# State scan: products of state and C summed by accumulating fp32 transposes, y turned back once per batch and block

### What does this kernel compute?

```python
def step(h, inp):                       # scanned over the 512 tokens of a sequence
    x_t, dt_t, B_t, C_t = inp
    dA = jnp.exp(dt_t[:, :, None] * A[None])
    dBx = dt_t[:, :, None] * B_t[:, None, :] * x_t[:, :, None]
    h = h * dA + dBx
    y = jnp.einsum('bdn,bn->bd', h, C_t)
    return (h, y)
...
y = ys.transpose(1, 0, 2) + x_act * D
y = y * jax.nn.silu(z)
return jnp.einsum('bld,md->blm', y, out_proj_w)
```

### Which lines change?

The bank of a block now holds y with tokens on partitions. Each add is four 128-column transposes that accumulate in PSUM; the start with D times x becomes four matmuls with x as the stationary side. When a batch is done, ScalarE copies the bank to SBUF (`keep_y`, in the next batch's first state), TensorE turns it back (`turn_back`, in the second state) and VectorE gates it from PSUM (`gate`, moved from the first state to the second). After the last batch the same three follow one another.

```diff
+        yb = sb("sc_y", [P, BLK * SEQ])
...
+        def back(b, k):
+
+            return UB if b + 1 < BATCH or k == 0 else TB[k - 1]
...
+                def keep_y(b, k):
+
+                    act.wait_ge(out.sem, out.at((b + 1) * STEPS - (BLK - 1 - k)))
+                    if b > 0:
+                        act.wait_ge(y_turned.sem, y_turned.at((b - 1) * BLK + k + 1))
+                    act.activation(Y[k], ACC[k][:, :], ACT.Copy).then_inc(y_kept.sem, 1)
...
+                            if isinstance(n, int) and n == 0 and b > 0:
+                                keep_y(b - 1, k)
                             if isinstance(n, int) and n == 0 and b + 1 < BATCH:
                                 keep_drive(b + 1, k)
...
+                for k in range(BLK):
+                    keep_y(BATCH - 1, k)
...
                 def gate(b, k):
 
-                    dve.wait_ge(out.sem, out.at((b + 1) * STEPS - (BLK - 1 - k)))
-                    dve.tensor_tensor(xact[:, cut(k, b)], ACC[k][:, :], zgate[:, cut(k, b)], ALU.mult) \
+                    dve.wait_ge(y_turned.sem, y_turned.at(b * BLK + k + 1))
+                    dve.tensor_tensor(xact[:, cut(k, b)], back(b, k)[:, :], zgate[:, cut(k, b)], ALU.mult) \
                        .then_inc(gated.sem, 1)
...
                             if isinstance(n, int) and n == 0:
                                 if b + 1 < BATCH:
                                     make_drive(b + 1, k)
-                                if b > 0:
-                                    gate(b - 1, k)
...
                             dve.tensor_tensor_scan(H[v % 4], DA[v % 3], TB[v % 3][:, :], 0.0, ALU.mult, ALU.add) \
                                .then_inc(scanned.sem, 1)
+                            if isinstance(n, int) and n == 1 and b > 0:
+                                gate(b - 1, k)
...
                 def skip(b, k):
 
                     if b > 0:
-                        pe.wait_ge(gated.sem, gated.at((b - 1) * BLK + k + 1))
-                    pe.matmul(ACC[k][:, :], diag[:, k * P:(k + 1) * P], xact[:, cut(k, b)], start=True, stop=False)
+                        pe.wait_ge(y_kept.sem, y_kept.at((b - 1) * BLK + k + 1))
+                    lo = k * TOKENS + b * SEQ
+                    for i in range(TPB):
+                        pe.matmul(ACC[k][:, i * P:(i + 1) * P], xact[:, lo + i * P:lo + (i + 1) * P],
+                                  diag[:, k * P:(k + 1) * P], start=(i == 0), stop=False, skip_group_check=True)
 
                 def add(m, phase, k, last):
                     pe.wait_ge(used.sem, used.at(m * BLK + (k + 1)))
-                    pe.matmul(ACC[k][:, :], c.ident[:, :], H[(phase * BLK + k) % 4], start=False, stop=last) \
-                      .then_inc(out.sem, 1)
+                    h = H[(phase * BLK + k) % 4]
+                    for i in range(TPB):
+                        done = pe.matmul(ACC[k][:, i * P:(i + 1) * P], h[:, i * P:(i + 1) * P], c.ident[:, :],
+                                         is_transpose=True, start=False, stop=last and i == TPB - 1,
+                                         skip_group_check=True)
+                    done.then_inc(out.sem, 1)
+
+                def turn_back(b, k):
+
+                    pe.wait_ge(y_kept.sem, y_kept.at(b * BLK + k + 1))
+                    if b + 1 < BATCH and k > 0:
+                        pe.wait_ge(gated.sem, gated.at(b * BLK + k))
+                    elif b + 1 < BATCH:
+                        pe.wait_ge(drive_kept.sem, drive_kept.at(min(b + 3, BATCH) * BLK))
+                    elif k == 0:
+                        pe.wait_ge(gated.sem, gated.at(b * BLK))
+                        pe.wait_ge(scanned.sem, scanned.at(BATCH * STEPS))
+                    for i in range(TPB):
+                        last = pe.transpose(back(b, k)[:, i * P:(i + 1) * P], Y[k][:, i * P:(i + 1) * P], c.ident[:, :])
+                    last.then_inc(y_turned.sem, 1)
...
+                            if whole and n == 1 and b > 0:
+                                turn_back(b - 1, k)
...
+                for k in range(BLK):
+                    turn_back(BATCH - 1, k)
```

More of the change, by code:

```diff
@@ L501, in mamba_scan @@
     diag_made, gated = counter(c, "sc_diag"), counter(c, "sc_gated")
+    y_kept, y_turned = counter(c, "mb_proj"), counter(c, "mb_zproj")
     with ExitStack() as s:
@@ L517, in mamba_scan @@
         ACC, TB, UB = c.banks[0:4], c.banks[4:7], c.banks[7]
+        Y = [yb[:, k * SEQ:(k + 1) * SEQ] for k in range(BLK)]
         cut = lambda k, b: slice(k * TOKENS + b * SEQ, k * TOKENS + (b + 1) * SEQ)
+        def back(b, k):
+            return UB if b + 1 < BATCH or k == 0 else TB[k - 1]
         def states(eng, b, state):
@@ L645, in turn_drive @@
                         pe.wait_ge(drive_kept.sem, drive_kept.at(n))
+                    if b >= 3 and k == 0:
+                        pe.wait_ge(gated.sem, gated.at((b - 2) * BLK))
                     for i in range(TPB):
@@ L705, in mamba_scan @@
                      (drive, BATCH * BLK), (drive_turned, BATCH * BLK), (drive_kept, BATCH * BLK),
-                     (diag_made, BLK), (gated, BATCH * BLK)):
+                     (diag_made, BLK), (gated, BATCH * BLK), (y_kept, BATCH * BLK), (y_turned, BATCH * BLK)):
             q.counted(n)
```

### What did one profiled run look like?

How to read it: one execution, slowest core, us unless ns; L and a number is a source line. 1 busy time by engine, 2 the same in 40 slices (tenths; PEclk the granted TensorE clock), 3 DMA queues, 4 the chain that set the end, 5 groups by cost and what they waited for, 6 DMA issues and landing times. The chain is left out here.

```text
span 4055.4 us, 68591 instructions
## 1 busy us (share of the span) xinstructions
PE 3283.2 (81%) x19700; PEld 2595.3 (64%) x19707; DVE 2809.6 (69%) x6227; ACT 2274.5 (56%) x5958; POOL 1766.8 (44%) x3039
## 2 busy tenths in 40 slices
PE   7799967925888489169999999999957499999575
PEld 3355556714777377058778778778745378888453
DVE  5699966646777666368858858768673378888742
ACT  3599923414777344068858868768602166666211
POOL 0299923567664045635535445446327400000165
PEclk9699977967999689579999999999956599999666
DMA  2011132440000335310000000000053500000435
GB/s 86 20 47 47 49 153 80 137 104 24 1 1 1 148 99 136 98 59 19 19 9 19 20 9 20 17 10 20 16 184 63 119 1 1 1 1 1 160 72 111
DMA packets 139453, 221.35 MB, mean 55 GB/s; under 512 B 28912, under 2 KB 114800, under 8 KB 137408
## 3 DMA queue, kind: packets, MB, share of 16 engines
q1 hardware_dynamic: 108432, 156.23, 11.6%
q0 software_dynamic: 30720, 61.44, 7.3%
HBM read 162.60 MB, written 54.80 MB: 54 GB/s over the span
## 5 line engine op out<-in xcount | busy, mean ns | idle before, releaser
L1242 POOL DMA_INDIRECT ex_xr<-scratch_rows,mo_token x288 | 287.0, 997 | 326.1 <-PE bank L1301 167.7
L596 POOL TENSOR_TENSOR sc_h<-sc_h,sc_c 128x512 f32<-128x512 f32 x256 | 327.0, 1291 | 198.1 <-DVE sc_h L633 190.1
L3034 DVE TENSOR_TENSOR sa_pT<-bank,sa_pT 128x512 fp32r<-128x512 f32 x512 | 329.9, 686 | 34.4 <-ACT sa_pT L2902 30.5
L2894 ACT ACTIVATE sa_p<-bank,sa_nm 128x512 f32<-128x512 f32 x512 | 347.0, 689 | 2.5 <-DVE sa_nm L3025 2.5
L633 DVE TENSOR_TENSOR_SCAN sc_h<-sc_da,bank 128x512 f32<-128x512 f32 x256 | 311.1, 1220 | 39.4 <-ACT sc_da L576 24.5
L2723 PE MATMUL bank<-sa_kT,sa_qT 128*128 128x512 f32 x1024 | 332.5, 436 | 1.5 <-DVE residual L3001 1.5
L3021 DVE TENSOR_REDUCE sa_mx<-bank 128x2 f32<-128x1024 f32 x256 | 312.4, 1220 | 25.7 <-PE bank L2725 22.0
L1319 PE MATMUL bank<-mo_w_gu,ex_xT 128*128 (+2 forms) x1152 | 315.7, 403 | 1.1 <-issue 0.5
L2747 PE MATMUL bank<-sa_pT,sa_v 128*128 128x256 f32 x2048 | 301.5, 290 | 16.9 <-DVE sa_pT L3034 16.5
L2747 PEld LDWEIGHTS bank<-sa_pT,sa_v 128*128 128x128 f32 x2048 | 260.2, 190 | 40.1 <-DVE sa_pT L3034 31.6
L2902 ACT ACTIVATE sa_pT<-bank 128x512 fp32r<-128x512 f32 x512 | 274.3, 585 | 7.9 <-PE bank L2735 0.7
(11 more groups left out here) (401 smaller groups left out, 9405.6 us busy)
## 6 DMA issues: line engine op xcount, KB each, us to landing
scratch_ys<-ex_yo SPq DMA_DIRECT2D x192, 128.0 KB, 2.1
mo_w_gu<-in_w_gu SPq DMA_DIRECT2D x2, 9216.0 KB, 26.8
sc_c<-scratch_c SPq DMA_DIRECT2D x64, 256.0 KB, 3.1
sa_share<-scratch_shares SPq DMA_DIRECT2D x256, 64.0 KB, 2.5
mo_w_dn<-in_w_dn SPq DMA_DIRECT2D x2, 4608.0 KB, 46.5
scratch_rows<-ln_stage SPq DMA_DIRECT2D x64, 128.0 KB, 1.9
mo_w_dn<-in_w_dn SPq DMA_DIRECT2D x2, 4096.0 KB, 34.8
ex_xr<-scratch_rows,mo_token POOLq DMA_INDIRECT x288, 2.8
```

The lines of the kernel that those rows point to most:

```text
L596: pool.tensor_tensor(h, h, C[u], ALU.mult).then_inc(used.sem, 1)
L1242: pool.indirect_dma_start(xr[u][:, :], None, rows, bass.IndirectOffsetOnAxis(ap=token[:, i:i + 1], axis=0), bounds_check=rows.shape[0] - 1 ...
L2894: act.activation(pr[h][:, :], SC[2 * s_ + h][:, :], ACT.Exp, bias=nm[:, col:col + 1], scale=SCALE, accum_out=rs[:, col:col + 1]).then_inc( ...
L3034: dve.tensor_tensor(spot(1), PT[h][:, :].rearrange("p (k n) -> p k n", k=TPB), spot(0).bitcast(F32), ALU.subtract).then_inc(*inc("kept_d"))
```

### How long did it take before?

| what | value |
|---|---|
| median of the timed runs | 4055.43 us |
| span of the profiled execution | 4055.4 us |
| first and last scan start (L633) | 171.3 and 524.5 us |
| last product (L596), last add (L671), starts | 525.8 and 527.6 us |
| L633 scan, L596 product, mean over 200 to 520 us | 1220 and 1288 ns |
| L576, L560 on ScalarE, mean | 708 and 711 ns |
| L606 next drive on VectorE, mean | 669 ns |
| stretch 280 to 320 us: PE, DVE, ACT, POOL busy | 40.00, 37.43, 38.63, 38.98 of 40 us |
| stretch 240 to 280 us (a change of batch): the same | 39.46, 36.21, 34.80, 34.34 of 40 us |
| granted clock of TensorE, 165 to 200, 200 to 560 us | 0.79, 1.00 |

### What happened to the run time?

New time over old: 0.9969, so close to no change.

The changed kernel takes 4043.13 us (median of 5 runs, 4040.61 to 4047.33), the kernel before 4055.51 us beside it (4052.91 to 4059.81). The ratio is 0.9969, with a 95% interval from 0.9957 to 0.9982: faster by 0.3%, some 12 us. The forecast was 4058 us, between 4048 and 4068.

A forecast was written before the change was run, and what follows sets the result against it. TensorE and GpSimd were taken to bound the step within a batch at once; -3 us there, +6.7 at changes of batch and +1.5 at the end gave +5, taken as +3: 4058 us, between 4048 and 4068.

The forecast's parts named there:

- GpSimd stands right beside it: Within a batch, GpSimd's products at 1.28 us bind with TensorE, so the step falls only to 1.28: about 3 us gained.
- the price at the changes of batch and at the end: Moved gate lengthens second-state steps, 2.2 us at each of three changes, 6.7 us; copy and turn after last batch, 1.5 us.
- The way to the other side that was named: Within a batch, GpSimd has room, the step falls to VectorE's 1.24 us, about 4043 us; faster by over 0.2% had 0.17.
- The reason for a step of 2.37 us at the changes: At a change of batch, scans follow every 2.37 us since VectorE has a drive and a gate beside each scan.
- smaller danger: In the scan, TensorE's clock of 1.00 falls as it gets idle; eight transposes at half speed outlast the step; no chance given.

### Why was the prediction wrong?

**The cause of the outcome.** In the kernel before TensorE alone set the step of 1.297 us within a batch, with 0.43 us for four transposes and 0.86 us for the fp32 add. With the add as four transposes the step falls to 1.226 us in the first batch and 1.236 us in the others. The runs show that this comes from TensorE's load and not from where the copy and the gate were put. With the add cut to half its columns and nothing else changed, the kernel before went to 1.226 us a step and 4033.38 us against 4054.64. With the old add put back into the changed kernel the step was 1.297 us and the time 4061.80 us. With TensorE filled up again by turning the drive twice the step was 1.310 us and the time 4063.57 us.

The two traces, up to the first output product, differ by 11.6 us. The steps within batches are 12.1 us shorter. The first eight steps of the stage are 2.8 us shorter. Of these, 1.6 us are not due to the cheaper add, as the kernel with the old add put back has them too; there TensorE's granted clock was 0.88 over 175 to 180 us, against 0.55 in the kernel before. The three changes of batch cost 0.2 us in sum, the end of the stage 2.9 us, and the first scan starts 0.3 us later.

**The step that failed: "GpSimd stands right beside it", so that the step falls only to 1.28 us, 3 us gained.** That TensorE is relieved and another engine then catches the step was right. GpSimd's floor was mis-sized: it is 1.236 us, not 1.28, and in the first batch ScalarE's 1.226 us counts and not GpSimd. The 1.28 came from a row of eight products in 10.26 us, which is a short piece of a longer run of products; their starts are (10.26 - 1.28) / 7 = 1.28 us apart, as uneven distances that average 1.297 us happened to be shorter in it. In the kernel before GpSimd was following the scans. Over most of a batch it does so at their step, and at the start of the stage, where two scans came closer together, it shows a shorter one:

```profile
200.11 58.33 POOL L596 TENSOR_TENSOR sc_h<-sc_h,sc_c 128x512 f32<-128x512 f32 x45
...
183.72 2.51 POOL L596 TENSOR_TENSOR sc_h<-sc_h,sc_c 128x512 f32<-128x512 f32 x2 [3.08 <-DVE sc_h L633]
```

Less one record of 1.28 us, the 45 products start (58.33 - 1.28) / 44 = 1.297 us apart, which is TensorE's step and says nothing of GpSimd. The two products start 1.23 us apart, less than the 1.28 us that was taken for the floor. After the change 56 products in one row, without a wait, give 1.236 us, although their records are 1.27 us long or more. The gain of this term was some 12 us and not 3. The Trainium skill, page "Perfetto Trace Analysis", section "GPSIMD Engine Instruction", says to time GpSimd by the spacing of the starts of consecutive instructions and not by the reported duration. This trace agrees: records of 1.28 us stand 1.236 us apart.

**A second term was mis-sized: the price at the changes of batch and at the end.** The forecast had the second state of a batch go from 1.29 to 1.85 us a step, 2.2 us more at each of three changes, 6.7 us, and 1.5 us at the end. Its 1.85 us was about right, as the four scans take 7.1 us at the first two changes. But in the kernel before they took 6.1 us there and not 5.2, and one of them waits 0.93 us for the turned drive, as TensorE had work left. After the gates eight scans now follow only 1.11 us apart, which wins back 1.0 us, and against that the first product for the next drive is held up by 1.9 and 2.4 us at the first two changes. The stretches of 20 steps around the changes took 32.2, 32.2 and 29.5 us before and 32.7, 33.2 and 28.2 us after: 0.2 us more in sum, where 6.7 were forecast. The end took 2.9 us more where 1.5 were forecast; 1.1 us of it is GpSimd, whose last product starts 2.4 us after the last scan and not 1.3.

With the old add back in the changed kernel, so that TensorE is full, the price is what the forecast said, 8.2 us, or nearly: each change took 1.7 us more and the end 2.2 us, 7.3 us in the trace, and the time rose by 7.3 us (0.18%, between 0.08% and 0.28%). From that kernel to the changed one the time falls by 18.7 us. The cheaper add shortens the stretches around the changes too, from 33.9, 33.9 and 31.2 us to the 32.7, 33.2 and 28.2 us above.

**The way to the other side that was named gives the time that was measured, by luck in part.** This rival gave GpSimd room below 1.28 us, a step of 1.24 us and 4043 us. Measured were 1.226 to 1.236 us and 4043.13 us. It was held for a case of small chance (0.17 for faster by over 0.2%) because GpSimd's row looked unbroken. It named VectorE's 1.24 us as the next limit, and that is not so: VectorE's scans stand 1.11 us apart when nothing holds them. GpSimd's own 1.236 us is the limit. With its product shortened to 448 columns the step was 1.226 us in every batch, and that is two operations of ScalarE, 0.613 us each. In that kernel's last steps, where ScalarE has one operation left in place of two, the scans went to 1.11 us.

**The reason for a step of 2.37 us at the changes was misread.** The prediction puts it down to VectorE, which has a drive and a gate beside each scan. But the scan at the end of that distance waits 1.16 us for ScalarE's decay. The three distances before it, with VectorE busy throughout, are 2.3 to 2.5 us, so that the number holds all the same. At the last of the three changes there is no next drive, and the scans of the first state were 1.7 us apart before the change too.

**The clock did not fall.** The prediction named as a smaller danger that TensorE's clock would go down with its load. The granted clock stayed at 1.00 (2.4 GHz) over 200 to 240 and 280 to 320 us, with all of TensorE's work there transposes. The Trainium skill, page "TensorE: Matmul & The Clock Gate", section "Part 4: PE-mode transpose", says that the full clock does not engage for transposes, as they don't count as busy in the same way. The rows say otherwise here and decide. What the lower clock would have cost can be taken from the opening of the scan in the kernel before, where the granted clock was 0.50 (1.2 GHz) over 165 to 175 us:

```profile
169.55 1.06 PE L659 MATMUL bank<-ident,sc_db 128*128 128x128 f32 x4
```

Less one record of 0.42 us, these transposes start 0.21 us apart, against 0.11 us in a row of 0.60 us at the full clock. Eight of them a step would take 1.7 us in place of the 1.297 us of the kernel before, and over the scan some 90 us would be lost; this is an estimate from these rows.

### What carries over to other kernels?

When two engines look full at the same step, find out which of them follows. The spacing of the starts where an engine has a backlog is its floor; a record's length, or the spacing while it follows another engine, is not. Here 1.28 in place of 1.236 us made a gain of 12 us look like one of 3. What a change adds should be priced in the kernel as it will be: with TensorE full the copies, turns and moved gates cost 7 us, and with the cheaper add the changes of batch and the end together took 3 us more than before. An fp32 sum through an identity costs TensorE 0.86 us for 512 columns and as four accumulating transposes 0.43 us, and where TensorE sets the step that pays here for an extra copy and turn once per 16 sums.

### What was not expected of the hardware?

A VectorE product of two SBUF tiles took 2.60 us in the changed kernel at the first change of batch and 3.08 us at the second, just as GpSimd had a backlog of products. It took 0.67 us with GpSimd's product shortened to 448 columns, or with the step at 1.297 us, where GpSimd's instructions have gaps between them. With the add cut to half its columns in the kernel before, where GpSimd has no gap either, it took 2.42 and 2.49 us. The scans, which read one of their inputs from PSUM, kept their 1.22 us beside the same products.

The Trainium skill, page "SBUF — State Buffer", section "🔬 SBUF: two separate sides", says that VectorE with two SBUF inputs and GpSimd take their shared pair of ports as an exclusive lock for a whole instruction, whoever starts first. The trace agrees that VectorE has to wait for GpSimd, but not that the wait ends with one instruction. The held product starts at 254.41 us, GpSimd's row of products ends at 250.27 + 6.19 = 256.46 us, and VectorE is done 0.55 us behind that. So it waited some 2 us, more than one product of 1.236 us, until GpSimd had nothing left to do; at the second change it is done 0.54 us behind the end of GpSimd's row as well. It goes the other way round too: GpSimd's products that run beside a drive product of VectorE have records of 1.58 to 1.64 us in place of 1.28. So once GpSimd is full, a rare operation on VectorE costs more than its length, and of the 7.5 us by which the scan ended earlier with the shorter product 4.3 us lie there.

Records overlap on other engines too: VectorE's scans, 1.21 to 1.22 us long, start 1.11 us apart where nothing holds them, so that a record is no floor for them either.
